# Layer 0 order and gather places, an even split of the keys with broadcast key rows, node moments on GpSimd, keys loaded first, and weight products in different array rows, in a four-layer GNN kernel

## The chip, the cores and the metric

One Trainium2 chip, one core. The metric is the device time of one execution in microseconds (us), lower is better. An engine name stands for one queue that runs in order: PE (TensorE matmul, PEld its weight loads), DVE (VectorE), ACT (ScalarE), POOL (GpSimd, which also issues the indirect DMAs), SP (which issues the other DMAs).

## The reference

50000 nodes with 64 scalars and 32 three-vectors each, 25000 edges. Four message-passing layers share one edge list, and each is followed by a residual sum and a layer norm over 160 features:

```
x = _layernorm(x + L0(x, edge_attr_16, edge_attr_4, ...))   # norm of both ends, CG product, attention over edges of a target
x = _layernorm(x + L1(x, node_vec1, src, dst, edge_attr_4, edge_attr_64, ...))
x = _layernorm(x + L2(x, node_vec1, src, dst, edge_attr_4, edge_attr_10, ...))
x = _layernorm(x + L3(x, edge_attr_3, edge_attr_64, ...))
# one layer (L1): h = x @ lin1;  w = silu(edge_scalars @ fc1) @ fc2
#   message = CG product of h[src] with edge_attr, scaled by w
#   out = segment_sum(message, dst) @ lin2 + x @ sc, gated
```

The CG (tensor) product gives per edge 64 + 32 scalars and 64 + 2 x 32 vectors; the weights `w` of an edge come in three products here: for scalars (`wab`), for vectors and the dot (`w34`), for the cross product (`w5`).

## The kernel before

All is fp32, with 51200 node rows (400 per partition) and 25600 edges in 200 tiles of 128, or 50 groups of four tiles. Nothing is scheduled by a planner: every engine runs a program written in order, and named semaphores tie them.

**Preparation.** A counting sort of the edges by `dst` and by `src`. `count` adds one-hot outer products (128 low values by 400 high values of the key) into PSUM, while SP writes zeros over the two sum tables (50 DMAs of 1.5 MB, `zeros`). `place` then finds for each tile the place of every edge: ACT copies the running places from PSUM (`offsets`, L678) and makes diagonals of three key bytes (`diagonals`, L671), PE turns these into rows of keys with a matrix of ones (`key_rows`, L627), DVE compares rows with the partition number (L519) and with the keys (`gt`, L524), PE reads each edge's row of places (L644), DVE picks from it (`gj`, L534) and adds (L539), and POOL scatters the edge's attributes with two indirect DMAs (L698), by `dst` and by `src`. SP loads the attributes (`rowt`, L429), in two buffers. A short run of row-wise steps follows, with two strided key loads.

**Edge stages**, one for each layer, over 50 groups of 512 edges. POOL gathers node rows (L770; layer 0 gathers both ends, also L774), DVE forms dot products, PE turns, projects (`scalars`, `vectors`), makes weight products (L889), output products (L945 to L954) and sums runs of equal keys (`sum_rows`, L960 and L966, where each tile needs the copy `M` of the one before, ACT L1137); POOL scatters the sums (L854). Layer 0 normalises both ends (`centre`, `variances`, `normalise`), and has an attention with running maxima (`running_max`, L1398 and L1400), `exponents` (L1404), `rescale` and `messages`. In its body for a group g, DVE runs `centre` of g+2 between `running_max` and `exponents`; POOL ends with `attention` of g+1 and then all of `gather` (8 indirect DMAs).

**Node stages**, one for each layer, over 100 groups of 512 nodes, ten buffers deep: SP loads `XI` and the sums `GN`, PE and DVE make the linear part (layers 1 to 3), DVE adds the residual (L1701, L1704, L1709 to L1712), takes `bn_stats` (L1718) and `bn_aggr` (L1723); POOL makes the reciprocal deviation (L1667, and a power, L1669), DVE the shift `NM` (L1730), ACT writes the normalised rows (L1639), SP stores them.

## Time and profile before

| | |
|---|---|
| median of 3 runs | 6717.21 us (6713.86 to 6730.07) |
| the profiled execution, its own time | 6719.2 us |
| its span, first to last instruction | 6717.3 us |
| mean granted TensorE clock | 0.860 |
| PE, DVE, POOL, ACT busy, share of the span | 73%, 67%, 53%, 43% |
| preparation, layer 0 edges, layer 0 nodes | 0 to 937, to 2699, to 3064 us |
| layer 1 edges and nodes | to 3868, to 4352 us |
| layer 2 edges and nodes | to 5035, to 5425 us |
| layer 3 edges and nodes | to 6265, to 6717 us |

The shares are averages over nine stages with different limits, so each stage has to be read by itself. Times of the profile differ from those of a run by the 1.9 us around the span.

### The profile page before, as it was taken

The numbers are of one execution on the slowest core, as the hardware profiler recorded it, in microseconds if no ns is written. First come the engines' busy times: TensorE is split into PE (matmuls) and PEld (weight loads), VectorE is DVE, ScalarE is ACT, GpSimd is POOL, SyncE is SP. The second block draws the span as 40 slices with busy tenths as digits, with TensorE's granted clock in tenths as the row PEclk, the third lists the DMA queues.
The fourth block names the chain that finished last, engine by engine and source line by source line (L and its number), as shares of the span: only waits on it lengthen the run. The fifth ranks groups of instructions, "written<-read, shape, count | busy, mean of one in ns | idle before, by whom it ended". The sixth has DMA issues, their size and how long they took to land.

```text
span 6717.3 us, 100163 instructions
## 1 busy us (share of the span) xinstructions
PE 4889.1 (73%) x23476; PEld 3439.2 (51%) x23476; DVE 4520.8 (67%) x14508; ACT 2921.3 (43%) x7452; POOL 3541.0 (53%) x3854
## 2 busy tenths in 40 slices
PE   5666637777777777006999878688887779999776
PEld 1233315555555555003555577655556745555676
DVE  8999947777767776565555589844448954444698
ACT  0678723333333333443333356533336733333476
POOL 0455536666666665445666522367762346666222
PEclk9999968787878888558999977799999989999887
DMA  9311131111111110892222167522228832122586
GB/s 420 123 46 46 47 30 36 34 36 33 35 34 34 35 36 24 270 284 85 55 54 53 47 218 233 192 61 65 63 59 252 276 97 54 52 50 54 164 255 221
DMA packets 581632, 715.82 MB, mean 107 GB/s; under 512 B 242555, under 2 KB 424651, under 8 KB 574895
## 3 DMA queue, kind: packets, MB, share of 16 engines
q1 hardware_dynamic: 482350, 549.74, 26.6%
q0 software_dynamic: 99200, 165.16, 9.1%
q8 instruction: 31, 0.51, 0.0%
q14 instruction: 51, 0.41, 0.0%
HBM read 421.33 MB, written 311.40 MB: 109 GB/s over the span
## 4 chain that ended last, share of the span: by engine, by line
PE 36%; issue 16%; DVE 15%; POOL 13%; DMA 11%; ACT 7%; SPq 2%; DVEq 0%; POOLq 0%; ACTq 0%
PE ps_f L889 15%; PE ps_o L960 5%; PE ps_o L966 4%; DVE sb_BN L1718 4%; PE ps_o L949 4%; PE ps_o L945 4%; DMA by_src<-sb_rowt,sb_pos_i 3%; DMA sb_GN<-agg_dst 3%; POOL sb_XG L770 3%; DMA sb_rowt<-attr_in 3%; POOL sb_XD L774 2%; PE ps_o L954 2%; DVE sb_GN L1692 2%; POOL sb_RS L1669 2%; DVE sb_MV L1723 2%
## 5 line engine op out<-in xcount | busy, mean ns | idle before, releaser
L1639 ACT ACTIVATE sb_XI<-sb_XI,sb_NM,sb_RS 128x160 f32<-128x160 f32 x1600 | 701.4, 509 | 449.4 <-DVE sb_NM L1730 449.3
L1667 POOL TENSOR_SCALAR sb_RS<-sb_MV 128x4 f32<-128x4 f32 x400 | 113.9, 285 | 1118.8 <-DVE sb_MV L1723 1118.8
L1137 ACT COPY sb_M<-ps_o 128x192 f32<-128x192 f32 (+2 forms) x800 | 245.4, 307 | 1014.9 <-PE ps_o L966 1008.6
L960 PEld LDWEIGHTS ps_o<-sb_MSG,sb_SEL 128*128 128x128 f32 x1600 | 325.3, 229 | 554.8 <-issue 554.8
L960 PE MATMUL ps_o<-sb_MSG,sb_SEL 128*128 128x192 f32 (+2 forms) x1600 | 478.9, 387 | 126.6 <-issue 110.2
L1275 DVE TENSOR_TENSOR sb_P<-ps_f,sb_S 128x512 f32<-128x512 f32 x200 | 138.0, 690 | 573.4 <-PE ps_f L889 573.3
L885 PE MATMUL ps_f<-sb_con,sb_XG 128*128 128x128 f32 (+1 forms) x1200 | 158.9, 276 | 456.0 <-DVE sb_XG L1253 456.0
L889 PE MATMUL ps_f<-sb_AT,sb_w 32*128 32x512 f32 (+3 forms) x600 | 339.4, 662 | 206.8 <-ACT sb_AT L1096 133.2
L854 POOL DMA_INDIRECT agg_dst<-sb_M,sb_IDX x400 | 409.0, 1022 | 152.4 <-issue 132.3
L770 POOL DMA_INDIRECT sb_XG<-x_a,sb_A x400 | 407.6, 1019 | 133.1 <-issue 118.0
L1601 PE MATMUL ps_o<-sb_w,sb_NTa 128*128 128x160 f32 (+1 forms) x2400 | 467.1, 351 | 0.5 <-ACT sb_NTz L1627 0.5
L1590 PE MATMUL ps_f<-sb_con,sb_XI 128*128 128x128 f32 x1200 | 219.2, 313 | 310.1 <-DMA sb_GN<-agg_dst 185.3
L889 PE MATMUL ps_f<-sb_HID,sb_w 64*128 64x512 f32 (+2 forms) x800 | 444.9, 638 | 0.0
L966 PE MATMUL ps_o<-sb_M,sb_CAR 128*128 128x192 f32 (+2 forms) x1500 | 424.9, 369 | 7.8 <-ACT sb_M L1137 0.2
L1669 POOL TENSOR_TENSOR sb_RS<-sb_RS,sb_con 128x4 f32<-128x4 f32 x400 | 408.3, 1021 | 33.4
L1601 PEld LDWEIGHTS ps_o<-sb_w,sb_NTa 128*128 128x128 f32 x2400 | 420.0, 238 | 1.0 <-DVE sb_GN L1692 0.6
L698 POOL DMA_INDIRECT by_dst<-sb_rowt,sb_pos_i x200 | 191.6, 958 | 424.3 <-issue 250.9
L1718 DVE BATCH_NORM_STATS2 sb_BN<-sb_XI 128x6 f32<-128x160 f32 x1600 | 401.8, 314 | 0.1
L885 PEld LDWEIGHTS ps_f<-sb_con,sb_XG 128*128 128x128 f32 (+1 forms) x1200 | 138.7, 137 | 458.9 <-issue 456.4
L671 ACT ACTIVATE sb_dg<-sb_con,sb_byte_f 128x128 bf16<-128x128 f32 x1200 | 372.7, 397 | 0.0
L1604 PEld LDWEIGHTS ps_o<-sb_w,sb_NTz 128*128 128x128 f32 x2400 | 367.0, 229 | 0.0
L1275 DVE TENSOR_TENSOR sb_P<-ps_f,sb_VT 128x512 f32<-128x512 f32 x350 | 235.8, 686 | 190.7 <-PE ps_f L889 190.5
(253 smaller groups left out, 13687.9 us busy)
## 6 DMA issues: line engine op xcount, KB each, us to landing
x_a<-sb_XI SPq DMA_DIRECT2D x200, 328.0 KB, 2.4
sb_XI<-x_a SPq DMA_DIRECT2D x200, 328.0 KB, 3.4
sb_GN<-agg_dst SPq DMA_DIRECT2D x200, 320.0 KB, 4.0
agg_dst<-sb_zeros SPq DMA_DIRECT2D x25, 1536.0 KB
agg_src<-sb_zeros SPq DMA_DIRECT2D x25, 1536.0 KB
sb_GN<-agg_dst SPq DMA_DIRECT2D x100, 384.0 KB, 3.8
sb_GN<-agg_src SPq DMA_DIRECT2D x100, 384.0 KB, 3.8
sb_XI<-x_in SPq DMA_DIRECT2D x100, 328.0 KB, 3.5
```

The source lines that it names most:

```text
L671: ins = act.activation(dg[:, u, k, r, :], ident, ACT.Copy, scale=byte_f[:, k, r, bass.ds(t, 1)])
L770: pool.indirect_dma_start(out=XG[:, u, q, S:S + XW], out_offset=None, in_=X_OF[L], in_offset=bass.IndirectOffsetOnAxis(ap=idx, axis=0)).th ...
L854: pool.indirect_dma_start(out=TABLE[L], out_offset=bass.IndirectOffsetOnAxis(ap=IDX[:, u, q:q + 1], axis=0), in_=src, in_offset=None, boun ...
L889: pe.matmul(bank[0:lhsT.shape[1], :], lhsT, rhs, start=True, stop=True).then_inc(sems[name], 1)
L960: pe.matmul(to, SEL[:, u, q, :], MSG[:, u, q, 0:MW[L]], start=True, stop=False, skip_group_check=True)
L966: pe.matmul(to, CAR[:, u, q, :], prev, start=False, stop=True, skip_group_check=True).then_inc(sems["p_sum"], 1)
L1275: dve.tensor_tensor(dst[0:rows, u, :], bank[0:rows, :], src[0:rows, u, :], ALU.mult).then_inc(sems[name], 1)
L1601: pe.matmul(O[:, b + q // 2, at:at + n], NTa[:, v % 2, q * P:(q + 1) * P], W(f"na{L}"), start=True, stop=True, skip_group_check=True)
L1604: ins = pe.matmul(O[:, b + q // 2, at:at + V], NTz[:, v % 2, :], W(f"nz{L}", c0=q * V, c1=(q + 1) * V), start=True, stop=True, skip_group_ ...
L1639: ins = act.activation(XI[:, v, q, 0:C], XI[:, v, q, 0:C], ACT.Identity, scale=RS[:, b, q:q + 1], bias=NM[:, b, q:q + 1])
L1669: pool.tensor_tensor(RS[:, b, :], RS[:, b, :], con[:, K_HALF:K_HALF + Q], ALU.pow).then_inc(sems["n_rs"], 1)
L1718: ins = dve.bn_stats(BN[:, b, q, :], XI[:, v, q, 0:C])
```

## The change

Seven edits, cut to their core:

1. Keys and constants are loaded first; clearing of buffers and the scaling of the weights move from DVE to POOL, the small weight edits behind the placement.
2. One-hots of 200 high by 256 low values, in two halves of 128 for PE, in place of 400 by 128.
3. Keys are turned once by PE and stored as rows (`key_rows` in DRAM); SP loads two rows per tile, broadcast to all partitions (`KR`). The diagonals, the matmuls with ones and the comparison L519 go; PE turns the one-hots instead (`c_flip`), and ACT copies them. `rowt` and `pos_i` have four buffers.
4. Layer 0: DVE takes the sums of `centre` (`feature_means`) ahead of `running_max`, `selectors` behind `direction`; POOL's gather is split; the last tile's second map and ACT's copies of it stand behind the maxima.
5. Layers 1 and 3: the hidden layer is made twice (128 rows), `w34` lies in rows 64 to 127, and the three weight products stand at two places between the row sums in place of three.
6. Layer 0: three copies of the radial rows, so that the three weight products use rows 0, 32 and 64.
7. Nodes: `bn_aggr` and the shift leave DVE; POOL works them out in nine operations.

```diff
-            dve.wait_ge(loaded, 64)
-            dve.tensor_tensor(w[:, :], w[:, :], XG_w, ALU.mult).then_inc(setup_done["dve"], 1)
+            dve.wait_ge(keys_loaded, 32)
...
+            sp.wait_ge(setup_done["dve"], 2)
+            sp.dma_start(key_rows.rearrange("(k i) p -> i k p", k=4), krow[:, :].rearrange("i (k p) -> i k p", k=4)).then_inc(keys_loaded, 16)
...
+            def load_keys(t, u):
+                sp.dma_start(KR[:, u % 2, :, :], rows_of[bass.ds(t, 1), :, :].broadcast_to([P, 2, P])).then_inc(key_in[u % 2], 16)
...
+                sp.dma_start(rowt[:, u, :], attr_in.rearrange("(t p) c -> t p c", p=P)[i * RB4 + u]).then_inc(row_in[u], 16)
+                if not (isinstance(i, int) and i == T4 - 1 and u >= RB4 - 2):
+                    sp.wait_ge(c_rank, i * RB4 + (u + 1))
+                    load_keys(i * RB4 + (u + 2), u)
```

```diff
                 else:
-                    cross(i, u, 2)
                     if not (isinstance(i, int) and i == u == 0):
                         scatter(i + (u - 1), 1 - u)
+                    if more3:
+                        gather(i + 1 + u, 1 - u, range(0, 1))
+                    cross(i, u, 2)
+                    if more3:
+                        gather(i + 1 + u, 1 - u, range(1, 3))
...
                     if more3:
-                        gather(i + 1 + u, 1 - u)
+                        gather(i + 1 + u, 1 - u, range(3, 4))
```

```diff
-                for q, piece in enumerate((scalar_weights, vector_weights, cross_weights, None)):
+                pieces = ((scalar_weights,), (vector_weights,), ()) if L == 2 else ((scalar_weights, vector_weights), (cross_weights,), ())
+                for q in range(Q):
                     sum_rows(i, u, q)
-                    if more and piece:
-                        piece(j, v)
+                    if more and q < Q - 1:
+                        for piece in pieces[q]:
+                            piece(j, v)
```

```diff
             def deviation(i, v):
...
-                pool.tensor_scalar(RS[:, b, :].unsqueeze(2), MV[:, b, :, 1:2], 1.0, EPS, ALU.mult, ALU.add).then_inc(sems["n_rs0"], 1)
-                onn(pool, "n_rs0", L, i, v)
-                pool.tensor_tensor(RS[:, b, :], RS[:, b, :], con[:, K_HALF:K_HALF + Q], ALU.pow).then_inc(sems["n_rs"], 1)
+                pool.tensor_tensor(DF[:, b, :].unsqueeze(2), bn[:, :, 1:2], bn[:, :, 4:5], ALU.subtract).then_inc(step, 1)
+                pool.tensor_tensor(sums, bn[:, :, 1:3], bn[:, :, 4:6], ALU.add)
...
```

The order in which engines meet the work changes at three places. First POOL in the loop of layer 0, one body: `sb_XG` and `sb_XD` are the gathered ends, `sb_C` the cross product, `sb_RST` the reciprocal deviations of the group after next. Before:

```order
L780 TENSOR_TENSOR sb_C<-sb_DX,sb_ER 128x384 [waits a_dx2]
L781 TENSOR_TENSOR sb_C<-sb_DX,sb_ER 128x384
L854 DMA agg_dst<-sb_G,sb_IDX 51200x192 [waits a_g]
L854 DMA agg_dst<-sb_G,sb_IDX 51200x192 x3
L811 TENSOR_TENSOR sb_RST<-sb_STAT,sb_con 128x16 [waits d_var]
...
L821 TENSOR_TENSOR sb_LA<-sb_LA,sb_w 128x256 [waits d_la]
L770 DMA sb_XG<-x_in,sb_A 128x164 [waits row_ready1]
L774 DMA sb_XD<-x_in,sb_A 128x164
```

And now:

```order
L885 DMA agg_dst<-sb_G,sb_IDX 51200x192 [waits a_g]
L885 DMA agg_dst<-sb_G,sb_IDX 51200x192 x3
L790 ISA
L794 DMA sb_XG<-x_in,sb_A 128x164 [waits row_ready0]
L798 DMA sb_XD<-x_in,sb_A 128x164
L804 TENSOR_TENSOR sb_C<-sb_DX,sb_ER 128x384 [waits a_dx2]
L805 TENSOR_TENSOR sb_C<-sb_DX,sb_ER 128x384
...
L848 TENSOR_TENSOR sb_LA<-sb_LA,sb_w 128x256 [waits d_la]
L794 DMA sb_XG<-x_in,sb_A 128x164
L798 DMA sb_XD<-x_in,sb_A 128x164
```

Before, eight gathers stood behind L821 (two are shown); now two do, two stand ahead of the cross product, behind a wait for the edge rows `row_ready`, and four behind it.

Second, PE in the loop of layer 1, the row sums with the weight products (`sb_HID`) of the next group. Before:

```order
L960 MATMUL ps_o<-sb_MSG,sb_SEL 128x192 [waits a_msg_s,d_v1,d_car]
L966 MATMUL ps_o<-sb_M,sb_CAR 128x192
L889 MATMUL ps_f<-sb_HID,sb_w 128x512 [waits d_hid]
L960 MATMUL ps_o<-sb_MSG,sb_SEL 128x192
L966 MATMUL ps_o<-sb_M,sb_CAR 128x192 [waits a_sum]
L889 MATMUL ps_f<-sb_HID,sb_w 128x512 [waits a_s2]
```

And now, the same place to the end of the row sums:

```order
L920 MATMUL ps_f<-sb_HID,sb_w 128x512 [waits d_hid]
L920 MATMUL ps_f<-sb_HID,sb_w 128x512 [waits a_s2]
L991 MATMUL ps_o<-sb_MSG,sb_SEL 128x192
L997 MATMUL ps_o<-sb_M,sb_CAR 128x192 [waits a_sum]
L920 MATMUL ps_f<-sb_HID,sb_w 96x512 [waits a_v]
L991 MATMUL ps_o<-sb_MSG,sb_SEL 128x192
L997 MATMUL ps_o<-sb_M,sb_CAR 128x192 [waits a_sum]
L991 MATMUL ps_o<-sb_MSG,sb_SEL 128x192
L997 MATMUL ps_o<-sb_M,sb_CAR 128x192 [waits a_sum]
```

Two products stand together, and none is left between the third and the fourth row sum.

Third, POOL in a node stage, one group; before there were two operations, L1667 and L1669. Now:

```order
L1721 TENSOR_TENSOR sb_DF<-sb_BN 128x4 [waits n_bn]
L1722 TENSOR_TENSOR sb_MV<-sb_BN 128x8
L1714 ISA
L1725 TENSOR_SCALAR sb_SQ<-sb_DF 128x4 [waits n_step]
L1727 TENSOR_TENSOR sb_SQ<-sb_SQ,sb_DF 128x4 [waits n_step]
L1729 TENSOR_TENSOR sb_RS<-sb_SQ,sb_MV 128x4 [waits n_step]
L1730 TENSOR_TENSOR sb_DF<-sb_MV,sb_con 128x4
L1733 TENSOR_SCALAR sb_RS<-sb_RS 128x4 [waits n_step]
L1735 TENSOR_TENSOR sb_RS<-sb_RS,sb_con 128x4 [waits n_step]
L1737 TENSOR_TENSOR sb_NM<-sb_DF,sb_RS 128x4 [waits n_step]
```

Each operation but two waits for the one before it.

## Rows read from the trace of the kernel before

**Rows 1.** Busy time by stage: stretch, length, then us (x instructions) of each engine, clock, DMA.

```profile
210.00:873.00 663.00, 444.45 (x1803) 219.73 (x1801) 598.06 (x2795) 525.37 (x1594) 383.26 (x396) 0.99 0.18 46
...
937.00:2699.00 1762.00, 1305.85 (x5850) 970.66 (x5850) 1227.78 (x3000) 580.33 (x1450) 1113.00 (x1150) 0.81 0.13 34
2699.00:3064.00 365.00, 0.00 (x0) 0.00 (x0) 219.86 (x1000) 175.43 (x400) 157.28 (x200) 0.50 0.89 274
3064.00:3868.00 804.00, 710.68 (x3200) 446.18 (x3200) 444.59 (x1000) 274.59 (x600) 489.11 (x500) 0.98 0.20 53
3868.00:4352.00 484.00, 371.56 (x2100) 352.02 (x2100) 434.76 (x1600) 302.68 (x801) 122.05 (x200) 0.75 0.68 221
...
5035.00:5425.00 390.00, 270.59 (x2100) 263.34 (x2100) 333.43 (x1400) 258.08 (x697) 120.80 (x200) 0.90 0.83 255
...
6265.00:6717.00 452.00, 328.75 (x2100) 322.08 (x2100) 391.53 (x1300) 307.06 (x800) 123.01 (x201) 0.80 0.74 235
```

**Rows 2.** Same view, at the end of the zero fill.

```profile
200.00:205.00 5.00, 1.53 (x6) 0.34 (x6) 4.36 (x13) 0.00 (x0) 0.00 (x0) 0.90 0.81 309
```

**Rows 3.** The scatters L698: duration ns min/median/max, first and last start.

```profile
L698 POOL DMA_INDIRECT by_dst<-sb_rowt,sb_pos_i x200: 952/957/1205, 220.0 to 876.4; - x100
```

**Rows 4.** Timeline of the placement: start, us, engine, what [idle before it <- releaser].

```profile
500.33 0.95 POOL L698 DMA_INDIRECT by_dst<-sb_rowt,sb_pos_i  x1 [0.30 <-issue]
...
502.31 0.48 DVE L519 TENSOR_SCALAR sb_oht<-ps_f,sb_con 128x256 f32<-128x256 f32 x1
...
502.94 0.89 ACT L678 COPY sb_off<-ps_o 128x400 f32<-128x400 f32 x2 [0.71 <-PE ps_o L637]
...
503.07 1.51 PE L644 MATMUL ps_o<-sb_off,sb_oht 128*128 128x400 f32 x4
...
504.25 0.96 POOL L698 DMA_INDIRECT by_dst<-sb_rowt,sb_pos_i  x1 [1.64 <-DMA sb_rowt<-attr_in]
```

**Rows 5.** Timeline of one body of layer 0's edges.

```profile
1807.84 1.21 POOL L770 DMA_INDIRECT sb_XG<-x_in,sb_A  x1 [0.17 <-issue]
...
1813.52 1.22 DVE L1400 TENSOR_TENSOR_SCAN sb_MB<-sb_MK,sb_MF 4x512 f32<-4x512 f32 x1
...
1815.50 0.39 SPq L743 DMA_DIRECT2D sb_A<-by_dst  x1
...
1816.91 1.05 PE L1056 MATMUL ps_f<-sb_con,sb_MB 4*128 4x4 f32 x8
...
1817.05 0.95 POOL L774 DMA_INDIRECT sb_XD<-x_in,sb_A  x1 [0.31 <-issue]
...
1819.66 0.42 DVE L1319 TENSOR_REDUCE sb_STAT<-sb_XG 128x4 f32<-128x256 f32 x1 [4.91 <-DMA sb_XD<-x_in,sb_A]
...
1821.12 0.16 DVE L1404 TENSOR_TENSOR sb_SG<-sb_SG,ps_f 128x16 f32<-128x16 f32 x1
...
1833.65 0.53 DVE L1345 TENSOR_TENSOR sb_XN<-sb_XN,sb_RST 128x256 f32<-128x256 f32 x1 [2.83 <-POOL sb_RST L811]
```

**Rows 6.** DMA view: edge rows, KB each, median us from issue to landing.

```profile
sb_A<-by_dst SPq DMA_DIRECT2D x150, 200.0 KB, 2.8
```

**Rows 7.** Timeline of the nodes of layer 0.

```profile
2851.18 0.79 DVE L1701 SCALAR_TENSOR_TENSOR sb_XI<-sb_XI,sb_GN 128x640 f32<-128x640 f32 x1
2851.46 0.56 POOL L1667 TENSOR_SCALAR sb_RS<-sb_MV 128x4 f32<-128x4 f32 x1 [1.88 <-DVE sb_MV L1723]
```

**Rows 8.** The same of the nodes of layer 1.

```profile
4100.17 0.19 POOL L1667 TENSOR_SCALAR sb_RS<-sb_MV 128x4 f32<-128x4 f32 x1 [3.22 <-DVE sb_MV L1723]
...
4100.44 1.01 POOL L1669 TENSOR_TENSOR sb_RS<-sb_RS,sb_con 128x4 f32<-128x4 f32 x1
...
4104.09 0.38 DVE L1723 BATCH_NORM_AGGREGATE sb_MV<-sb_BN 128x2 f32<-128x6 f32 x4
```

**Rows 9.** Timeline of layer 1's row sums: one weight product, one copy of sums.

```profile
3501.15 1.12 PE L889 MATMUL ps_f<-sb_HID,sb_w 64*128 64x512 f32 x2
...
3503.16 0.32 ACT L1137 COPY sb_M<-ps_o 128x192 f32<-128x192 f32 x1 [1.58 <-PE ps_o L966]
```

More of the change, by code:

```diff
@@ L50 @@
 NEG = -1.0e30
+JH = NJ // 2
+RB4 = 4
 A64, A4, A10, A16, A3, ASRC, ADST, AW = 0, 64, 68, 78, 94, 97, 98, 100
@@ L609, in count @@
                 for r in range(2):
-                    ins = pe.matmul(F[r][:, 0:NJ], oh_lo[:, u, r, :], oh_hi[:, u, r, :], start=False, stop=False, skip_group_check=True)
+                    for h in range(2):
+                        lo, hi = one_hot(oh_hi, oh_lo, u, r, h)
+                        ins = pe.matmul(F[r][:, h * JH:(h + 1) * JH], lo, hi, start=False, stop=False, skip_group_check=True)
                 ins.then_inc(c_cnt, 1)
@@ L634, in place @@
                 pe.wait_ge(c_hot2, t + 1)
+                wait(pe, c_oht, t - 1)
+                pe.sem_inc(gate, 1)
+                for r in range(2):
+                    for h in range(2):
+                        lo, _ = one_hot(oh_hi, oh_lo, w2, r, h)
+                        ins = pe.matmul(F[2 + w2][:, (2 * r + h) * P:(2 * r + h + 1) * P], lo, ident_b[:, :], start=True, stop=True, skip_group_check=True)
+                ins.then_inc(c_flip, 1)
                 pe.wait_ge(c_offs, t + 1)
@@ L636, in place @@
                 for r in range(2):
-                    ins = pe.matmul(O[:, r, 0:NJ], oh_lo[:, u, r, :], oh_hi[:, u, r, :], start=False, stop=False, skip_group_check=True)
+                    for h in range(2):
+                        lo, hi = one_hot(oh_hi, oh_lo, w2, r, h)
+                        ins = pe.matmul(O[:, r, h * JH:(h + 1) * JH], lo, hi, start=False, stop=False, skip_group_check=True)
                 ins.then_inc(c_upd, 1)
-                if not last:
-                    key_rows(t + 1, 1 - u)
@@ L641, in place @@
                 pe.wait_ge(c_oht, t + 1)
                 wait(pe, c_pick, t - 1)
+                pe.sem_inc(gate, 1)
                 for r in range(2):
-                    ins = pe.matmul(reached(u, r), oht[:, u, r, :], off[:, u, r, :], start=True, stop=True)
+                    for h in range(2):
+                        ins = pe.matmul(reached(w2, r), oht[:, w2, r, h, :], off[:, w2, r, h * JH:(h + 1) * JH], start=h == 0, stop=h == 1)
                 ins.then_inc(c_g, 1)
-            key_rows(0, 0)
@@ L1455, in attention_body @@
                 logits(i, u)
-                if more:
-                    selectors(j, v)
+                if more2:
+                    feature_means(i + 1, u)
                 running_max(i, u)
@@ L1469, in attention_body @@
                     direction(i + 1, u)
+                if more:
+                    selectors(j, v)
+                if more2:
                     normalise(i + 1, u)
@@ L1565, in body @@
                 behind(store, i, v, 2, first)
+                behind(measured, i, v, 1, first)
                 behind(kept, i, v, 4, first)
@@ L1734, in body @@
                 residual(i, v)
-                behind(shift, i, v, 1, first)
                 moments(i, v)
```

299 lines of the change are left out of this document (162 added, 137 removed).

## The prediction

> **What bounds the kernel now.** I read the stages first [rows 1], then the place in each where one wait ends last.
>
> *Placement* (210 to 873 us) is a pipeline over 200 tiles. Its scatters start at 220.0 and the last at 876.4 [rows 3], so a tile takes 656.4 / 199 = 3.30 us. DVE is busy for 598 of 663 us, 2.99 a tile [rows 1]. POOL's own need is lower: a scatter of 0.95 us and 0.30 of issue ahead of it make 1.25 to 1.26, two of them 2.5 to 2.53 a tile; at 504.25 it sat 1.64 us waiting for the edge attributes, which have two buffers [rows 4]. So DVE and the two buffers set the 3.30.
>
> *Layer 0's edges* take 1762 us for 50 groups, 35.2 each, with no engine full: PE 26.1, DVE 24.6, POOL 22.3 a group [rows 1]. The loop runs through latencies. POOL starts eight gathers at 1807.84 and the last at 1817.05; DVE, 4.91 us idle, sees the data land at 1819.66, forms sums and centres, and only then reaches `exponents` at 1821.12, though PE had begun the maxima's matmuls at 1816.91 [rows 5].
>
> *The nodes*: in layers 1 to 3 DVE is the fullest (4.35 of 4.84 us a group, 3.33 of 3.90, 3.92 of 4.52); layer 0's 3.65 us go with a DMA share of 0.89 [rows 1].
>
> *Edges of layer 1* (layer 3 has the same body) are PE's: 14.2 of 16.1 us a group [rows 1].
>
> **The change, part by part.**
>
> *Start.* Keys first let counting begin earlier, but POOL's scatters still have to wait for the whole zero fill, and the key rows lie behind that fill in SP's queue. Between 200 and 205 us the DMA share is still 0.81 [rows 2], so the fill ends at about 204. Key rows out and two broadcast rows in cost about two landings of 2.8 us each (a transfer of like size [rows 6]), and POOL starts at about 211 in place of 220.0: -9 us. The one-hots' change (528 columns down to 456) is hidden by the fill as well.
>
> *Placement.* DVE loses L519 (0.48 [rows 4]) and half the width of the two picks; 2.99 falls to about 2.2. The new ring is ACT's copy of the turned one-hots, PE's reading of places, PE's turning of the next ones: reading is 1.51 [rows 4] with the same columns in all, a copy of 512 columns is at least half of the 0.89 that 800 columns take [rows 4], say 0.55, turning is an estimate of 0.4, from the same matmul rows; about 2.45 with the hand-overs, 2.9 if turning costs double. Both lie at or under POOL's 2.53. Four attribute buffers take away the 1.64 us waits. I take 2.57 a tile (bounds 2.5 and 3.0): 656 falls to 514. With the start: **-151 us** (-65 to -165). SP's new step (wait for `c_rank`, then the next key row) also stands ahead of the next attribute load; that is needed some three tiles later, so nothing waits.
>
> *Layer 0 edges.* Two gathers instead of eight stay behind `attention`. They start at 1807.84; the second starts about 1.4 us later, and landing takes 1819.66 - 1817.05 = 2.6 [rows 5], so the sums can be formed at about 1811.9. DVE then runs the maxima, which end 0.5 us later than now (L1400 ended at 1814.74), centres, and meets `exponents` when PE's maxima are through. These stand ahead of a quarter of the second map now, so at about 1817.8: 3.1 to 3.3 us sooner than 1821.12. Two things take some back. ACT's copies of the second map now come behind the exponentials, which holds `messages` by 0.5. And POOL meets `gather` of group g+3 ahead of `cross`: its edge rows are loaded only after `running_max` of g (SP at 1815.50, 0.76 us after L1400's end [rows 5]) and land 2.8 later [rows 6], 3.6 after the maxima's end; two gathers of 1.25 follow, then the cross product, which DVE now misses by about 0.4. Net 2.2 us a group. `selectors` goes into DVE's 2.83 us wait for the power [rows 5] and costs nothing; without that cover it is 1.4. The clock: it is 0.81 on average here [rows 1], a mix of both levels (1.2 and 2.4 GHz); a shorter idle of PE ahead of the row sums may lift it. I take 2.5 (bounds 1.0 and 3.8) for 49 groups: **-122 us** (-50 to -185).
>
> The three radial copies triple two small POOL operations, behind the power and beside DVE's `normalise`: nothing, and up to 0.8 us a group if that cover is gone.
>
> *Edges of layers 1 and 3.* A product is 1.12 us [rows 9], four passes through PE for two products. PE now has two back to back in different rows, and no product between the last two row sums; there the copy of 0.32 [rows 9] and its hand-overs lie bare, about 0.4. If only the passes that stand next to each other overlap, one of four is saved, 0.45, and the sum is about zero; if none, +0.4; if the second product vanishes, -0.6. I take -0.1: **-5 us** a layer (-30 to +20), **-10** for both. Layer 2 keeps its order.
>
> The Trainium skill ("TensorE: Matmul & The Clock Gate", Part 3, packing small matmuls) states that matmuls in distinct row groups run concurrently. By that the sum would be the -0.6 a group, -60 us for both layers instead of -10. No row here shows two such products side by side.
>
> *Nodes.* DVE loses four aggregates (0.38 [rows 8]), their dependency gap and the shift, about 0.5 together. In their place POOL has eight small operations and the power. One costs 0.19, the power 1.01, a hand-over 0.08 [rows 8]: 8 x 0.19 + 1.01 + 6 x 0.08 = 3.0 us. But in layer 0 the same small operation took 0.56, and it began inside DVE's residual sum with its two SBUF operands (2851.18 to 2851.97) and ended just behind it [rows 7]. Each group has 0.8 us of such DVE time in layers 0 and 2 (L1701), and three such operations (L1709, L1710, L1712) in layers 1 and 3. If one or two operations meet it, POOL needs 3.4 to 3.8. What remains of DMA: share times time, 0.89 x 3.65 = 3.25, and 3.24 in layer 2 [rows 1]. So per layer of 100 groups: layer 0 stays (POOL 3.4 to 3.8, against 3.65): 0; layer 1 -50; layer 2, where POOL comes close, -12; layer 3 -40. **-102 us** (-180 to +50).
>
> The Trainium skill ("GPSIMD Engine Reference", Key points) says GpSimd shares its SBUF interfaces with VectorE and contends with DVE instructions of two SBUF inputs. It speaks against this part, and the trace agrees (0.56 against 0.19); the sum above already has one or two such meetings.
>
> **Sum.** 6717.3 - 151 - 122 - 10 - 102 = 6332 for the span; the execution's own time lies 1.9 above, 6334, and stands 2.0 above the median of the runs. I predict 6335 us.
>
> **Rivals.**
>
> *POOL limits the nodes.* Three or four operations meet DVE's two-operand work, POOL needs 4.4 us a group: layer 0 +75, layer 2 +50, layer 1 -40, layer 3 -10: +75 in place of -102, so 6510. For it: the 0.56 of layer 0 is the rule there, not the exception. Against: the power, a third of the chain, reads little.
>
> *Layer 0's gain is lost to the wait for edge rows.* Only 1 us a group is left, 6335 + 73 = 6410. For it: the 3.6 us that the rows need are as long as what is won. Against: DVE needs the cross product late.
>
> *Placement at 3.0 a tile*, because key rows arrive late or the ring of ACT and PE is longer: +86, 6420. Against: two tiles of lead, over 5 us, for a 2.8 us landing.
>
> *The packing rule holds in full*: second products cost nothing, and layer 0's PE path shortens with them: 6335 - 60 = 6275.
>
> *Slower than before.* Every small POOL operation costs the 0.56 of layer 0: 8 x 0.56 + 1.01 + 0.48 = 6.0 us a group, 2400 us for nodes that now take 365 + 484 + 390 + 452 = 1691: +709 in place of -102, about 7145. It decides from 4.9 us a group on, (1691 + 283) / 400. Against it: in layer 1 the same operation, outside DVE's two-operand work, costs 0.19 [rows 8].
>
> *The keys' head start counts in full*, 9 us becoming 30: another -20, inside the range; the fill speaks against it.
>
> **How the numbers follow.** Forecast 0.56, own range 6270 to 6410; POOL-limited nodes 0.12; layer 0 lost 0.10; placement at 3.0 0.06; packing in full 0.11; slower 0.05. Range 6240 to 6450: it takes in all but the first and the last rival. A difference of 0.3% (20 us) is about what a measurement tells from no change. Faster 0.94, same 0.01, slower 0.05.
>
> **What would show it.** Right: POOL's scatters start near 211 and follow each other every 2.57 us to about 725, with POOL nearly full; layer 0's edges take some 1640 us, with POOL idle ahead of its first gather for edge rows; node stages near 365, 434, 378 and 412 us, without DVE waiting for POOL; edges of layers 1 and 3 within 25 us of now. Wrong: small POOL operations above 0.3 us on average in the nodes; DVE waiting for `key_in` in the placement; `cross` of layer 0 more than 1 us late; a TensorE clock that falls in the placement, whose ring would then stretch.

## The result, and the profile after

The changed kernel takes 6392.5 us (median of 4 runs, 6386.4 to 6398.3) against 6715.5 for the kernel before on the same chip: ratio 0.9516, 95% interval [0.9498, 0.9535]. Its profiled execution spans 6390.2 us. Forecast were 6335 us in a range of 6240 to 6450. Of the 382 us that the forecast took off, 323 came, and they did not come where the sum put them:

| stage (us, from the first gather or node load to the next) | before | after | difference | forecast |
|---|---|---|---|---|
| up to layer 0's first gather | 937.4 | 800.4 | -137 | -151 |
| layer 0, edges | 1762.2 | 1722.9 | **-39** | -122 |
| layer 0, nodes | 366.8 | 371.0 | +4 | 0 |
| layer 1, edges | 802.2 | 763.9 | **-38** | -5 |
| layer 1, nodes | 484.1 | 436.6 | -47 | -50 |
| layer 2, edges | 682.6 | 679.0 | -4 | 0 |
| layer 2, nodes | 396.1 | 401.1 | +5 | -12 |
| layer 3, edges | 836.0 | 779.3 | **-57** | -5 |
| layer 3, nodes | 450.0 | 436.0 | -14 | -40 |

The same code gives a stage time that differs by 4 to 12 us from one profile to the next. Layer 1's nodes took 436.6 us here and 439 to 449, 443 on average, in the eleven experiments that leave them alone, so some 6 of their 47 us may be chance. Differences of 4 or 5 us in this table show nothing.

The sums over stretches of the profile after (stretch, its length, then PE, PEld, DVE, ACT, POOL busy with the count of instructions, TensorE clock, DMA share, GB/s): the placement, edges and nodes of layer 0, the same of layer 1, edges of layer 3. They answer to [rows 1].

```profile
220.00:740.00 520.00, 430.77 (x3180) 375.07 (x3179) 442.67 (x2584) 272.74 (x594) 389.72 (x400) 1.00 0.45 109
800.00:2523.00 1723.00, 1256.36 (x5850) 973.09 (x5850) 1285.39 (x3000) 584.78 (x1450) 1181.16 (x1150) 0.81 0.14 34
2523.00:2894.00 371.00, 0.00 (x0) 0.00 (x0) 183.21 (x500) 175.41 (x400) 306.57 (x900) 0.50 0.88 271
2894.00:3658.00 764.00, 667.27 (x3200) 437.76 (x3200) 463.86 (x1000) 274.67 (x600) 506.29 (x500) 0.98 0.21 55
3658.00:4095.00 437.00, 310.70 (x2100) 302.82 (x2100) 394.64 (x1100) 309.23 (x801) 351.14 (x901) 0.85 0.75 245
5175.00:5954.00 779.00, 684.87 (x3200) 445.17 (x3200) 381.87 (x900) 251.73 (x550) 539.70 (x500) 0.95 0.22 54
```

Layer 0's edges are still full on no engine, and DVE's busy time rose from 1228 to 1285 us for the same 3000 instructions.

**The placement.** The line of the scatters (minimum, median and maximum in ns, first and last start), which answers to [rows 3]:

```profile
L721 POOL DMA_INDIRECT by_dst<-sb_rowt,sb_pos_i x200: 952/959/1222, 220.5 to 737.2; - x100
```

From 220.5 to 737.2 is 516.7 / 199 = 2.60 us a tile. The pace is the forecast's 2.57; the start is not its 211. Why shows in the timeline, where SyncE issues the loads of the key rows (L451) only at 213.73 and VectorE waits for them until 216.75. The first scatter follows 3.8 us behind that:

```profile
178.56 1.13 SPq L446 DMA_DIRECT2D key_rows<-sb_krow  x1
213.73 0.93 SPq L451 DMA_DIRECT2D sb_KR<-key_rows  x2
216.75 0.35 DVE L533 SCALAR_TENSOR_TENSOR sb_gt<-sb_KR,sb_key_f,sb_con 128x128 f32<-128x128 f32 x1 [10.86 <-DMA sb_KR<-key_rows]
```

**Layer 0's edges.** Part of the chain that ended last (start, length, piece), one group long, from the maxima of one group to those of the next:

```profile
1731.58 1.23 DVE sb_MB L1439
...
1732.97 0.27 SPq L770
...
1733.56 2.73 DMA sb_A<-by_dst
...
1737.13 0.34 POOL sb_XG L794
...
1741.22 1.13 POOL sb_XG L794
...
1746.88 4.21 POOL sb_RST L838
...
1759.40 1.08 POOL sb_XG L794
...
1760.79 2.96 DMA sb_XD<-x_in,sb_A
1763.77 0.07 DVE sb_STAT L1354
...
1765.86 1.23 DVE sb_MB L1439
```

This is a ring. The maxima release the load of group g+3's edge rows; GpSimd waits for these, and runs its whole program behind them up to its last gather; with that landed, VectorE forms the sums, and only then the next maxima, because the change put `feature_means` ahead of `running_max`. The maxima's backward scans of the 50 groups started at 995.0 to 2666.7 us before and at 867.2 to 2490.4 after: 34.1 us a round before, 33.1 now. The waits of the stretch 1000 to 2400 us (42 groups; total, times, longest) name the two transfers of the ring and the late cross product:

```profile
POOL sb_XG L794 <- DMA sb_A<-by_dst: 114.5, 42, 3.8
DVE sb_C L1345 <- POOL sb_C L805: 75.8, 34, 2.5
DVE sb_STAT L1354 <- DMA sb_XD<-x_in,sb_A: 56.4, 42, 2.3
```

GpSimd stands idle 2.7 us a group for edge rows. VectorE waits 2.2 us for the cross product in 34 of the 42 groups, 1.8 on average over all, where the forecast had it late by 0.4.

### The profile page after: what moved, and what is told of

It is laid out like the page before. It is cut to its first block, busy times and chain, and to the rows that moved or that the text cites. A ratio compares the mean times of both kernels' runs of the same rounds, so it can differ in the third digit from the quotient of the medians.

```text
span 6390.2 us, 104434 instructions
## 1 busy us (share of the span) xinstructions
PE 4682.8 (73%) x25280; PEld 3581.3 (56%) x25280; DVE 4290.7 (67%) x12296; ACT 2683.8 (42%) x6452; POOL 4424.7 (69%) x6661
## 4 chain that ended last, share of the span: by engine, by line
PE 38%; POOL 22%; issue 15%; DMA 8%; ACT 7%; DVE 5%; SPq 4%; POOLq 1%; DVEq 0%; ACTq 0%
PE ps_f L920 13%; POOL sb_RS L1735 5%; PE ps_o L997 4%; PE ps_o L991 4%; PE ps_o L980 3%; PE ps_o L976 3%; SPq L440 3%; POOL sb_XG L794 2%; PE ps_o L985 2%; DMA sb_GN<-agg_dst 2%; DMA sb_XD<-x_in,sb_A 2%; POOL sb_RST L838 2%; POOL sb_RS L1733 2%; POOL sb_XD L798 2%; ACT sb_M L1172 2%
## 5 line engine op out<-in xcount | busy, mean ns | idle before, releaser
L991 PEld LDWEIGHTS ps_o<-sb_MSG,sb_SEL 128*128 128x128 f32 x1600 | 322.0, 224 | 502.4 <-issue 502.4
L991 PE MATMUL ps_o<-sb_MSG,sb_SEL 128*128 128x192 f32 (+2 forms) x1600 | 457.6, 373 | 169.5 <-issue 152.9
L1735 POOL TENSOR_TENSOR sb_RS<-sb_RS,sb_con 128x4 f32<-128x4 f32 x400 | 423.9, 1060 | 33.3
L997 PE MATMUL ps_o<-sb_M,sb_CAR 128*128 128x192 f32 (+2 forms) x1500 | 431.2, 373 | 17.5 <-ACT sb_M L1172 0.2
L1650 PE MATMUL ps_o<-sb_w,sb_NTa 128*128 128x160 f32 (+1 forms) x2400 | 433.8, 333 | 0.2 <-ACT sb_NTz L1676 0.2
L1650 PEld LDWEIGHTS ps_o<-sb_w,sb_NTa 128*128 128x128 f32 x2400 | 391.8, 225 | 0.5 <-issue 0.4
L794 POOL DMA_INDIRECT sb_XG<-x_in,sb_A x200 | 217.3, 1087 | 228.3 <-DMA sb_A<-by_dst 134.6
L1760 DVE SCALAR_TENSOR_TENSOR sb_GN<-ps_o,sb_XI,sb_GN 128x192 f32<-128x192 f32 (+1 forms) x800 | 263.5, 392 | 136.2 <-PE ps_o L1653 135.6
L920 PE MATMUL ps_f<-sb_AT,sb_w 32*128 32x512 f32 (+3 forms) x600 | 256.6, 632 | 134.1 <-ACT sb_AT L1131 134.1
L1653 PEld LDWEIGHTS ps_o<-sb_w,sb_NTz 128*128 128x128 f32 x2400 | 347.0, 219 | 0.0
L1639 PEld LDWEIGHTS ps_f<-sb_con,sb_XI 128*128 128x128 f32 x1200 | 148.2, 160 | 338.6 <-issue 337.7
L976 PE MATMUL ps_o<-sb_w,sb_P 128*128 128x128 f32 (+2 forms) x1600 | 274.4, 318 | 83.3 <-ACT sb_M L1172 82.9
```

What stands on the lines that cost most here:

```text
L794: pool.indirect_dma_start(out=XG[:, u, q, S:S + XW], out_offset=None, in_=X_OF[L], in_offset=bass.IndirectOffsetOnAxis(ap=idx, axis=0)).th ...
L920: pe.matmul(bank[0:lhsT.shape[1], :], lhsT, rhs, start=True, stop=True).then_inc(sems[name], 1)
L976: pe.matmul(O[:, q, 0:sw + V], P1[:, u, e], W(f"oab{L}"), start=True, stop=False, skip_group_check=True)
L991: pe.matmul(to, SEL[:, u, q, :], MSG[:, u, q, 0:MW[L]], start=True, stop=False, skip_group_check=True)
L997: pe.matmul(to, CAR[:, u, q, :], prev, start=False, stop=True, skip_group_check=True).then_inc(sems["p_sum"], 1)
L1639: pe.transpose(a_bank[:, q * P:(q + 1) * P], XI[:, v, q, 0:P], ident)
```

## Experiments

All are edits of the changed kernel, which took 0.9516 of the time before. The stage times come from one profile each, in the way of the table above. The kernel before was timed beside each experiment and took 6692 to 6725 us, so total times are best compared by their ratios.

**e1: edge rows loaded ahead of the wait for the maxima.** SyncE's loop is turned so that a row load no longer stands behind the link row's wait:

```diff
-                if L == 0:
...
-                    two_before(sp, "d_mb", L, i, u)
-                    sp.dma_start(MK[V3:V3 + H, u, 0:GRP], links[bass.ds(i * 2 + u, 1), :].broadcast_to([H, GRP])).then_inc(link_ready[u], 16)
...
+                with sp.Fori(1, HALF - 1) as i:
+                    for u in range(2):
+                        link(i, u)
+                        load(i + 1, u)
```

> The changed kernel, but SyncE issues the edge rows of group g+3 ahead of the wait for the maxima of its link row, so that they land long before GpSimd's first gather needs them. Theory A (layer 0 is now a ring: maxima, load of the edge rows, GpSimd's program, last gather, sums, maxima; GpSimd stands 2.2 to 2.3 us idle per group for the rows): that idle time goes, 2.2 x 49 = -105 us, layer 0's edges from 1723 to about 1615 us, the kernel at about 6285 us. Rival B (the missing 83 us of the forecast are DVE's, whose operations lie longer beside GpSimd's): layer 0's edges stay within 15 us of 1723 and the kernel at 6375 to 6395 us; GpSimd's idle time moves to the next wait.

Measured: 6370 us, ratio 0.9476 [0.9459, 0.9492]; layer 0's edges 1697 us, -26 and not -105. The wait for rows is gone, but others grew (stretch 1000 to 2400 us, 43 groups):

```profile
POOL sb_RST L851 <- DVE sb_STAT L1389: 97.6, 43, 2.8
POOL agg_dst L898 <- ACT sb_G L1220: 66.0, 38, 2.2
```

Theory A's wait was real, its price wrong. Rival B's ranges are missed too, and VectorE's lengthened operations are not what holds the stage: its busy time rose further, from 1285 to 1366 us, while the stage became shorter. Behind the row ring lay a second one, almost as long. Its chain reads scatter, gathers, power (L851), normalisation, means (L1501), the projection on the matrix engine, ACT's copy G (L1220), scatter.

**e2: gathers late.** All eight gathers stand behind `attention`, and the cross product comes first, as before; VectorE keeps the new order.

```diff
+                    cross(i, u, 2)
                     if not (isinstance(i, int) and i == u == 0):
                         scatter(i + (u - 1), 1 - u)
-                    if more3:
-                        gather(i + 1 + u, 1 - u, range(0, 1))
-                    cross(i, u, 2)
-                    if more3:
-                        gather(i + 1 + u, 1 - u, range(1, 3))
...
-                        gather(i + 1 + u, 1 - u, range(3, 4))
+                        gather(i + 1 + u, 1 - u)
```

> The changed kernel, but all eight gathers of layer 0 stand behind the attention's work on GpSimd again, with the cross product first and the scatter behind it, as in the kernel before; everything else stays. Theory A (the order on GpSimd gave layer 0's gain of 39 us, and half of what it gave was lost to the wait for rows): layer 0's edges return to about 1760 us, the kernel at 6430 us. Rival (the 39 us come from the matrix engine, whose weight products stand in different array rows and whose second map is split around the maxima): layer 0's edges stay near 1723 us, the kernel at 6390 to 6400 us.

Measured: 6744 us, ratio 1.0031 [1.0020, 1.0043]: all of the change's gain is lost. Layer 0's edges take 2069 us, 346 more. Neither theory had this. The sums, and so the maxima, now wait for eight gathers, and everything else for the maxima (34 groups):

```profile
ACT sb_MC L1219 <- PE ps_f L1087: 386.6, 34, 14.5
POOL sb_C L804 <- ACT sb_DX L1132: 336.7, 34, 13.0
DVE sb_STAT L1350 <- DMA sb_XD<-x_in,sb_A: 297.0, 34, 11.9
```

**e5: layer 0's order of before on GpSimd and VectorE.** e2, and the sums behind the maxima again:

```diff
-                if more2:
-                    feature_means(i + 1, u)
                 running_max(i, u)
                 if more2:
+                    feature_means(i + 1, u)
                     centre(i + 1, u)
```

> The changed kernel, with layer 0's order of the kernel before on both engines: all eight gathers behind the attention's work on GpSimd, cross product first, and VectorE forms the feature sums behind the maxima. The matrix engine's part (rows, split second map) and everything else stay. Theory (gathers late and feature sums ahead of the maxima made one ring in e2, which cost 346 us; with the sums behind the maxima again the loop is that of the kernel before, less the 9 us that e3 showed for the rows): layer 0's edges 1745 to 1765 us, the kernel at 6425 us (6410 to 6440). Rival (the split second map and ACT's order give layer 0's gain, GpSimd's order none): layer 0's edges within 15 us of 1723, the kernel at 6380 to 6405 us.

Measured: 6519 us, ratio 0.9702 [0.9675, 0.9729]; layer 0's edges 1839 us: outside both. With the cross product first, GpSimd waits for ACT's copy of the second map, which the change moved behind the exponentials (stretch 1000 to 2400 us):

```profile
POOL sb_C L804 <- ACT sb_DX L1132: 190.0, 44, 7.3
```

**e9: e5, and the second map in one piece, ACT's copies early.**

```diff
-                for q in range(Q - 1):
-                    second_map(q)
+                for q in range(Q):
+                    ins = second_map(q)
+                ins.then_inc(sems["p_out2"], 1)
                 on(pe, "d_mb", 0, i, u)
...
+                on(act, "p_out2", L, i, u)
+                spread_d(i, u, 2, 256)
+                act.copy(HS1[:, :, :], O[:, :, V3:160]).then_inc(sems["a_hs"], 1)
                 on(act, "p_mc", L, i, u)
```

> The kernel of e5 (layer 0's old order on GpSimd and VectorE), and the second map is computed in one piece ahead of the maxima's matmuls, with ACT's copies of it ahead of the exponentials, as in the kernel before. Theory (in e5 the cross product stood first on GpSimd and waited 190 us in total for copies that the change moved behind the exponentials, and these behind VectorE's sums and the gathers): the wait goes, layer 0's edges from 1839 back to 1745 to 1765 us, the kernel at 6430 us. Rival (the three radial copies or the rows of the weights cost it): layer 0's edges stay above 1800 us, the kernel above 6475 us.

Measured: 6492 us, ratio 0.9653 [0.9637, 0.9669]; layer 0's edges 1801 us. That lies in the rival's ranges, just above 1800 us, but does not show the rival's cause. Half of e5's loss is explained, the other 38 us against the kernel before are not. What still differs there are the selectors' place on VectorE, the tripled copies and the rows of the weights; I did not separate them. The trace points at the selectors, which no longer stand ahead of the maxima: VectorE waits there 61.0 us over 40 groups for ACT (L1433, stretch 1000 to 2400 us), against 18.3 over 41 in the kernel before (L1398), 1.1 us a group more. That is no less than the loss of 0.8 a group, but not shown to be its cause.

**e7: e1, and the means ahead of the normalisation.**

```diff
-                if more2:
-                    normalise(i + 1, u)
                 means(i, u)
                 if more2:
+                    normalise(i + 1, u)
                     dots(i + 1, u)
```

> The kernel of e1 (edge rows loaded ahead), and VectorE forms the means of layer 0 ahead of the normalisation, in the time in which it waits for GpSimd's power. Theory C (the ring of e1 is: scatter, gathers, power, normalisation, means, matrix engine, ACT's copy G, scatter; GpSimd waits 1.5 us a group for G and 2.2 for the variances): G is ready 2 to 4 us sooner, the wait for it goes: layer 0's edges from 1697 to about 1630 us, the kernel at about 6300 us. Rival D (VectorE is late with the normalised features then, and the maxima wait in place of the scatter): layer 0's edges 1690 to 1740 us, the kernel at 6365 to 6410 us.

Measured: 6300 us, ratio 0.9379 [0.9353, 0.9404]; layer 0's edges 1620 us (forecast 1630), 77 less than e1. Theory C's times came, and GpSimd's wait for G, 66.0 us in e1, is 0.9 us, once (stretch 1000 to 2300 us).

```profile
POOL sb_RST L851 <- DVE sb_STAT L1389: 113.1, 42, 2.8
POOL agg_dst L898 <- ACT sb_G L1220: 0.9, 1, 0.9
```

That it is the shorter path alone is not shown. The means themselves also became shorter. In e1 they ran beside GpSimd's products (L823), in e7 they run beside its power (L851). First e1, then e7 (count, busy, mean ns, wait):

```profile
L1501 DVE TENSOR_TENSOR sb_MN<-sb_M,sb_DEN 128x256 f32<-128x256 f32 x150 | 99.2, 712 | 0.0
```

```profile
L1501 DVE TENSOR_TENSOR sb_MN<-sb_M,sb_DEN 128x256 f32<-128x256 f32 x150 | 44.1, 349 | 0.0
```

With the fourth of them (830 ns in e1, 373 in e7) this is 78 us over the stage, and they lie on the ring of e1.

**e10: e7 with the second map in one piece.** The edit is e9's part on the matrix engine and on ACT, applied to e7.

> The kernel of e7 (edge rows ahead, means ahead of the normalisation), with the second map in one piece and ACT's copies ahead of the exponentials. Theory (the maxima's matmuls and ACT's copy of the maxima lie on the ring of VectorE and the matrix engine, so the split is worth about 0.7 us a group there): layer 0's edges from 1620 to 1655 us, the kernel at about 6335 us. Rival (what bounds e7's loop is GpSimd, for which the cross product's input comes sooner then): layer 0's edges 1590 to 1620 us, the kernel at 6270 to 6300 us.

Measured: 6402 us, ratio 0.9521 [0.9505, 0.9537]; layer 0's edges 1710 us, 89 more than e7 where 35 were expected. The sign is the theory's, the size is not. Layer 0's edges of e7, then of e10 (columns as above):

```profile
800.00:2420.00 1620.00, 1180.32 (x5850) 924.88 (x5850) 1254.13 (x3000) 582.93 (x1450) 1159.57 (x1150) 0.86 0.15 37
```

```profile
800.00:2509.00 1709.00, 1255.62 (x5850) 996.47 (x5850) 1293.16 (x3000) 586.13 (x1450) 1165.12 (x1150) 0.80 0.14 35
```

The granted clock fell from 0.86 to 0.80 and PE's time for the same 5850 matmuls rose by 75 us. I can't tell how much of the 89 us is the clock's and how much the order's, since the one came with the other.

**e3: all weight products from array row 0.**

```diff
-ROW34, ROW5 = (32, 64, 0, 64), (64, 0, 0, 0)
+ROW34, ROW5 = (0, 0, 0, 0), (0, 0, 0, 0)
```

> The changed kernel, but all weight products read array rows from 0 on again; the order of the products, the three radial copies and the doubled hidden rows stay. Theory P (two products that stand in different rows go through the array together, and that is layer 1's 38 and layer 3's 57 us): both are lost and a little more, since a bare copy is left in the new order: layer 1's edges at 800 to 815 us, layer 3's at 835 to 850 us, the kernel at 6480 us (6455 to 6500). Rival O (the order alone, two products behind one row sum, gave it): both stages stay within 8 us of 764 and 779, the kernel at 6390 to 6400 us. Layer 0: within 10 us of 1723 under both, since its ring runs through GpSimd.

Measured: 6510 us, ratio 0.9679 [0.9656, 0.9702]; layer 1's edges 807 us, layer 3's 838, layer 0's 1732. Theory P holds in both layers; the time lies 10 us above its range, at the upper end if taken by the ratio (0.9679 x 6715.5 = 6500). The pair of products behind the first row sum, first after, then e3:

```profile
3307.84 1.13 PE L920 MATMUL ps_f<-sb_HID,sb_w 64*128 64x512 f32 x4
```

```profile
3311.68 1.98 PE L920 MATMUL ps_f<-sb_HID,sb_w 64*128 64x512 f32 x4
```

In layer 3 the products' line (L920) is busy 52 us longer in e3 than in the changed kernel (327.2 against 274.9), and the row sums (L991, L997) 9 us. There the granted clock falls to its lower level inside some bodies of e3: 0.50 from 5608 to 5610 us, where the row sums take 0.85 us in place of 0.49.

**e6: the products apart, in their new rows.**

```diff
-                pieces = ((scalar_weights,), (vector_weights,), ()) if L == 2 else ((scalar_weights, vector_weights), (cross_weights,), ())
+                pieces = ((scalar_weights,), (vector_weights,), (cross_weights,))
```

> The changed kernel, but the three weight products of layers 1 and 3 stand one behind each of the first three row sums, as before, and read the new array rows. Theory P1 (only products next to each other go through the array together): the gain is lost, layer 1's edges back to 802 and layer 3's to 836 us (both within 8), the kernel at 6485 us. Rival P2 (a product in its own rows overlaps whatever stands beside it): both stages stay within 10 us of 764 and 779, the kernel at 6380 to 6400 us.

Measured: 6500 us, ratio 0.9670 [0.9643, 0.9698]; layer 1's edges 803 us, layer 3's 828. P1 holds: each product costs its own time again, with a row sum between them. Layer 3's 828 us is at the edge of P1's range, 8 us below the kernel before.

```profile
3303.13 1.12 PE L920 MATMUL ps_f<-sb_HID,sb_w 64*128 64x512 f32 x2
3304.18 0.59 PE L991 MATMUL ps_o<-sb_MSG,sb_SEL 128*128 128x192 f32 x2
3304.61 0.49 PE L997 MATMUL ps_o<-sb_M,sb_CAR 128*128 128x192 f32 x2
3305.03 1.12 PE L920 MATMUL ps_f<-sb_HID,sb_w 64*128 64x512 f32 x2
```

So in layer 1 neither the rows alone (e6) nor the order alone (e3) gives anything, and in layer 3 the rows alone give 8 us at most. In the new order the rows give 0.86 us a group in layer 1 (806.9 - 763.9 over 50).

**e4: the nodes' aggregates and shift on VectorE again**, in all layers:

```diff
+                    for q in range(Q):
+                        ins = dve.bn_aggr(MV[:, b, q, :], BN[:, b, q, :])
+                    ins.then_inc(sems["n_mv"], 1)
```

> The changed kernel, but the aggregates and the shift of the nodes' norm are on VectorE again, as before, in all four layers. Theory (each stage's difference in the nodes is this edit's alone): layer 0's nodes 371 to 367, layer 1's 437 to 484, layer 2's 401 to 396, layer 3's 436 to 450 us, together +52, the kernel at about 6445 us. Rival (what was gained is SyncE's new wait ahead of a store or the end of the edge stage before it): the node stages stay within 5 us of what they are and the kernel at 6390 to 6400 us.

Measured: 6444 us, ratio 0.9581 [0.9563, 0.9600], 52 us more by the times and 44 by the ratios; stages 367, 483, 393 and 447 us. Each is within 3 us of what was expected: the moments give nothing or a small loss in layers 0 and 2, 46 us in layer 1 (40 against the 443 that its nodes take on average in the other profiles), 11 in layer 3.

**e8: the key rows stored between the two zero fills.**

```diff
+                if table is agg_dst:
+                    sp.wait_ge(setup_done["dve"], 2)
+                    sp.dma_start(key_rows.rearrange("(k i) p -> i k p", k=4), krow[:, :].rearrange("i (k p) -> i k p", k=4)).then_inc(keys_loaded, 16)
...
-            sp.wait_ge(setup_done["dve"], 2)
-            sp.dma_start(key_rows.rearrange("(k i) p -> i k p", k=4), krow[:, :].rearrange("i (k p) -> i k p", k=4)).then_inc(keys_loaded, 16)
```

> The changed kernel, but the key rows are stored between the zero fills of the two tables in place of behind both. Theory (the first scatter starts at 220.5 us in place of my 211 because the store of the key rows, issued behind the fill, lands at 213.7 us, about 9 us after the fill's end, and not in 2.8): the key rows are loaded by about 208 us, VectorE no longer waits for them, and the first scatter starts at 214 to 216 us, set by the seeding of the places; the kernel 5 us faster. Rival (attributes or the seeding set the start already): first scatter at 219 to 221 us.

Measured in one profile: first scatter at 217.9, neither the theory's 214 to 216 nor the rival's 219 to 221, and 2.6 us sooner than in the changed kernel. The one run took 6407 us, and 3 us can't be told in it. VectorE still waits for the key rows, to 214.14, though their loads stand directly behind the fill now:

```profile
214.14 0.35 DVE L534 SCALAR_TENSOR_TENSOR sb_gt<-sb_KR,sb_key_f,sb_con 128x128 f32<-128x128 f32 x1 [22.57 <-DMA sb_KR<-key_rows]
```

The sums of the changed kernel over 200 to 213.7 us point at the reason, in the last but one column: after 205 us little moves, but it moves until 213.7.

```profile
200.00:205.00 5.00, 1.01 (x4) 0.93 (x4) 3.83 (x8) 0.00 (x0) 0.00 (x0) 0.65 0.90 353
205.00:210.00 5.00, 3.38 (x8) 1.69 (x8) 0.89 (x5) 1.66 (x2) 0.00 (x0) 0.66 0.11 41
210.00:213.70 3.70, 2.93 (x12) 2.19 (x12) 0.00 (x0) 1.89 (x5) 0.00 (x0) 0.74 0.06 22
```

The kernel before, which has no key rows, shows the same tail, up to 212 us:

```profile
205.00:210.00 5.00, 2.65 (x7) 1.91 (x8) 2.96 (x10) 0.00 (x0) 0.00 (x0) 0.50 0.06 27
210.00:212.00 2.00, 2.00 (x6) 0.65 (x4) 0.00 (x0) 0.56 (x2) 0.00 (x0) 0.50 0.03 9
```

**e11: one radial copy, layer 0's products from row 0.**

```diff
-                    rb = RB[:, u, :, :].rearrange("p q (k c) -> p q k c", k=3)
...
+                    pool.tensor_copy(RB[:, u, :, 16:32], A[:, u, :, A16:A16 + 16])
...
-ROW34, ROW5 = (32, 64, 0, 64), (64, 0, 0, 0)
+ROW34, ROW5 = (0, 64, 0, 64), (0, 0, 0, 0)
```

> The changed kernel, but layer 0 makes one radial copy in place of three and its weight products all read array rows from 0 on; layers 1 to 3 as they are. Theory (the tripled copies run beside VectorE's normalisation and lengthen it; e3 showed 9 us for the rows alone): the first normalisation line (XN, 128x256) falls from 579 to about 470 ns and the second (XG, 128x384) from 696 to about 590 ns, layer 0's edges 1710 to 1732 us, so the rows' gain in layer 0 is mostly spent on the copies. Rival (the longer normalisation comes from something else, the copies are free): both lines stay at 579 and 696 ns, layer 0's edges at 1732 us as in e3.

The one run took 6428 us. VectorE's first normalisation line (count, busy, mean ns, wait), of the changed kernel, then of e11:

```profile
L1384 DVE TENSOR_TENSOR sb_XN<-sb_XN,sb_RST 128x256 f32<-128x256 f32 x100 | 57.9, 579 | 92.2 <-POOL sb_RST L838 92.2
```

```profile
L1381 DVE TENSOR_TENSOR sb_XN<-sb_XN,sb_RST 128x256 f32<-128x256 f32 x100 | 47.2, 472 | 97.7 <-POOL sb_RST L835 97.7
```

The copies lengthen VectorE's work as the theory said (579 against 472 ns, 696 against 585 in the other line). But layer 0's edges took 1745 us, longer than e3's 1732 and than the theory's 1710 to 1732, at a clock of 0.79 in place of 0.82. The gain of the shorter lines is not seen in the loop. It was taken back in part elsewhere on VectorE: `VV<-VV,U`, which meets GpSimd's cross product in some groups, took 1279 ns on average against 786 in e3, 25 us over the stage.

**e12: the best version.** It is e7 with the selectors ahead of the sums and maxima, the moments on VectorE in layers 0 and 2, and e8's store. The selectors' edit:

```diff
                 logits(i, u)
+                if more:
+                    selectors(j, v)
                 if more2:
                     feature_means(i + 1, u)
```

> The kernel of e7, with VectorE's selectors of layer 0 back ahead of the feature sums and the maxima, where it stands 1.8 us idle for the last gather; with them the nodes of layers 0 and 2 have their moments on VectorE again, and the key rows are stored between the two zero fills as in e8. Theory (in e7 the power ends at 1627.5 and the normalisation starts at 1628.5 because of selectors and means, and the 1.37 us of the selectors fit into the wait for the gather): 0.9 us a group less, layer 0's edges from 1620 to about 1576 us; nodes of layer 0 367 and of layer 2 393 us (4 and 8 less), the first gather of layer 0 3 us sooner; the kernel at about 6300 - 44 - 12 - 3 = 6240 us. Rival (the selectors are late for nothing behind the means, and ahead of the maxima they delay these): layer 0's edges 1620 to 1660 us, the kernel at 6285 to 6330 us.

Measured: 6264 us, ratio 0.9355 [0.9339, 0.9370], against e7's 0.9379 (the kernel before took 6692 us beside e12 and 6723 beside e7). Layer 0's edges take 1607 us, 13 less than e7, not 44; layer 0's nodes 368, layer 2's 390. The selectors' place is worth a third of the 44 us that were expected. The two ratios' intervals overlap, so that e12 beats e7 is likely and not shown; that both beat the changed kernel is.

## Why the prediction was right or wrong

The total was right in its range, through misses of both signs, and that is partly luck. Had the edges of layers 1 and 3 given the 10 us of the forecast and not 95, the kernel would have taken 6478 us, outside the range.

- **Start, -9: wrong.** It was about 0. The step "the fill ends at about 204" read the DMA share of 0.81 [rows 2] as the end; a thin tail of the transfers lasts to about 213.7, and the key rows lie behind it. The trace before has the tail too, but [rows 2] stops ahead of it. e8 shows that the store's place in SyncE's program is worth 2.6 us, and that key rows loaded right behind the fill still land at 214.1. Some 2 us more are VectorE's: from its first ranks to the first scatter it needed 3.8 us, and the sum had left 1.4.
- **Placement, 2.57 us a tile: right**, 2.60 measured. `rowt` and `KR` hold next to nothing up: between 240 and 735 us, GpSimd waited 1.2 us in all for the one and VectorE 5.3 for the other.
- **Layer 0's edges, -122: mis-sized**, -39. The row load "3.6 after the maxima's end" was seen, and was there, but the step priced it by what VectorE would miss of the cross product (0.4 us; measured 1.8), not by what it does to GpSimd, whose every later instruction moves with it. The sum followed one chain, gathers to exponents, and never closed it to a ring; and it took 3.1 to 3.3 us as won though a second ring (e1, e7) was only 0.5 us shorter than the first (33.1 us a round after, 32.6 in e1). It also took 2.5 us a group where its own working gives 2.2. This is the rival "layer 0's gain is lost to the wait for edge rows", and it went further than its 1 us a group: 0.8 was left.
- **The tripled radial copies, nothing: wrong in mechanism.** They cost VectorE 0.11 us on each of three operations a group. They also cost GpSimd 0.32 us a group (L822 and L823, 504 and 533 ns, against 289 and 426 before), and GpSimd's whole program is on the ring. In the loop no price was found (e11).
- **`selectors` in the 2.83 us wait, nothing: not shown either way** in the changed kernel. In e7, where that wait has gone, 13 us at most (e12).
- **Edges of layers 1 and 3, -5 each: wrong**, -38 and -57. The step that failed is the overlap of "the passes that stand next to each other", one of four. All of the second product overlaps, 1.13 against 1.98 us, and the new order costs about 0.1 us a group (802.2 against e3's 806.9, no more than profiles differ by), not 0.4. The prediction's own rows also give more than it wrote: a pass is half of 1.12, 0.56 and not 0.45, and a product that vanishes gives 0.4 - 1.12 = -0.72 a group and not -0.6, or 36 us a layer. The Trainium skill ("TensorE: Matmul & The Clock Gate", Part 3) says that matmuls in distinct row groups run concurrently; by that rule these stages would have been forecast at -30 each, and the trace agrees with it: the pair takes the time of one product. I gave it 0.11. In layer 3, where e3 is 1.18 us a group slower, the products' line accounts for 1.05 and the row sums for 0.18, part of both because the clock is at its lower level inside some bodies of e3.
- **Nodes, -102: mis-sized**, -52. Layers 0 and 1 came as forecast, layer 2 gave nothing for -12. Layer 3 gave -14 for -40 (e4: 11): there PE waits for loads and VectorE for PE, so VectorE's saved time was not what ended last. The waits of 5990 to 6350 us show it, where in layer 1's nodes (3690 to 4090 us) VectorE waits only 4.9 us for PE:

```profile
PE ps_f L1639 <- DMA sb_GN<-agg_src: 76.0, 60, 4.0
...
DVE sb_GN L1756 <- PE ps_o L1653: 37.8, 29, 3.5
```

  GpSimd's small operations did meet VectorE's. In layer 1's nodes their means differ:

```profile
L1735 POOL TENSOR_TENSOR sb_RS<-sb_RS,sb_con 128x4 f32<-128x4 f32 x100 | 105.4, 1054 | 8.3
L1733 POOL TENSOR_SCALAR sb_RS<-sb_RS 128x4 f32<-128x4 f32 x100 | 68.0, 680 | 6.8
L1721 POOL TENSOR_TENSOR sb_DF<-sb_BN 128x4 f32<-128x4 f32 x100 | 20.3, 203 | 35.2 <-DVE sb_BN L1786 32.9 <-issue 2.1
```

  One takes 680 ns on average where another, as small, takes 203. In the timeline it lies beside the last step of VectorE's residual sum:

```profile
3855.01 0.82 DVE L1780 TENSOR_TENSOR sb_XI<-sb_Z,sb_XI 128x640 f32<-128x640 f32 x1
3855.10 0.79 POOL L1733 TENSOR_SCALAR sb_RS<-sb_RS 128x4 f32<-128x4 f32 x1
```

  The eight small operations take 0.32 us on average there, above the 0.3 that the prediction named as a sign of being wrong. The whole chain is 351 / 100 = 3.5 us busy and, with its hand-overs of 0.46, just under 4.0, where the forecast's 3.4 to 3.8 had them in it.

Of the rivals, the packing rule came in full and beyond its price, 95 us against 60, and with it layer 0's loss to the edge rows; POOL-limited nodes, placement at 3.0, "slower" and the keys' head start did not. Another sign that the prediction named came as well: `cross` more than 1 us late in layer 0. In sum, the span fell 58 us less than the forecast: 14 us less before layer 0, 83 less in its edges, 50 less in the nodes, against 85 more in the edges of layers 1 and 3 and 4 in those of layer 2.

## What to carry to other kernels

When an order is changed in a loop without a full engine, close the chain: follow it from a wait through every engine's queue back to the same wait one round later, and price each ring, since a gain is worth only what the next longer ring allows (e1: 26 of 105 us; with e7's second edit 103). Edits that move one half of a pair are dangerous alone: new sums ahead of the maxima cost 231 us (e2 against e5) where the gathers stay late. Here small products paid in different array rows only side by side, and then the second was free.
